# Rows of C by DMA broadcast from device memory in a selective-scan stage

**Profiler page.** The page is one execution under the profiler, slowest core; times in us unless marked ns, Lnnn a source line. Parts: engine busy times, 40 slices in busy tenths (PEclk is TensorE's granted clock), DMA queues, the critical chain, the costliest instruction groups (busy, mean ns, idle before and its releaser), DMA issues.

```text
span 472.4 us, 4221 instructions
## 1 busy us (share of the span) xinstructions
PE 377.8 (80%) x1334; PEld 150.4 (32%) x1334; DVE 349.0 (74%) x335; ACT 251.5 (53%) x296; POOL 264.6 (56%) x142
## 2 busy tenths in 40 slices
PE   0474799548787897978878778888986999999995
PEld 0361353113233242333333233333742222222221
DVE  2996934529888999899999897999665765554543
ACT  2221243987466766668667666684167234434342
POOL 2803200117879989799898987996100443334343
PEclk9976699959699999799999999999999999999998
DMA  9001000100000000000000000000410000000002
GB/s 184 22 16 42 0 1 17 50 1 0 0 1 1 0 0 2 0 0 1 1 0 0 0 0 1 0 1 1 127 41 0 1 0 1 0 0 1 0 0 44
DMA packets 11490, 6.60 MB, mean 14 GB/s; under 512 B 7104, under 2 KB 11200, under 8 KB 11472
## 3 DMA queue, kind: packets, MB, share of 16 engines
q1 hardware_dynamic: 8800, 5.11, 4.3%
q10 hardware_dynamic: 2672, 1.26, 1.4%
HBM read 5.06 MB, written 0.52 MB: 12 GB/s over the span
## 4 chain that ended last, share of the span: by engine, by line
PE 37%; DVE 24%; POOL 21%; ACT 8%; issue 8%; DMA 1%; DVEq 0%; SPq 0%; POOLq 0%; ACTq 0%
POOL arena L350 17%; PE PA L824 13%; DVE arena L1130 9%; PE PB L863 5%; PE PB L751 5%; POOL xnT L361 4%; PE PB L854 2%; DVE dt L1223 2%; PE PB L767 2%; PE PA L671 1%; PE PB L671 1%; DVE PA L1125 1%; PE PA L776 1%; ACT xnT L522 1%; PE PB L744 1%
## 5 line engine op out<-in xcount | busy, mean ns | idle before, releaser
L350 POOL TENSOR_TENSOR arena<-arena 128x1024 f32<-128x1024 f32 x64 | 155.5, 2440 | 29.3 <-DVE arena L1130 17.1
L751 PE MATMUL PB<-arena,cst 128*128 128x512 f32 x252 | 125.8, 623 | 22.3 <-POOL arena L350 22.2
L1130 DVE TENSOR_TENSOR_SCAN arena<-arena,PA 128x1024 f32<-128x1024 f32 x44 | 100.6, 2287 | 7.3 <-ACT arena L509 6.1
L375 POOL TENSOR_TENSOR xnT<-xnT,tmpB 128x512 f32<-128x512 f32 x32 | 40.6, 1269 | 95.1 <-DVE tmpB L1231 95.1
L514 ACT COPY arena<-PB 128x1024 f32<-128x1024 f32 x64 | 64.7, 1010 | 41.8 <-POOL arena L350 24.3
L751 PEld LDWEIGHTS PB<-arena,cst 128*128 128x128 f32 x252 | 47.7, 196 | 71.8 <-issue 33.9
L1125 DVE TENSOR_TENSOR PA<-u,PA 128x1024 f32<-128x1024 f32 x44 | 53.5, 1215 | 18.7 <-PE PA L734 18.7
L1223 DVE TENSOR_TENSOR dt<-dt,PA 128x1024 f32<-128x1024 f32 x24 | 29.3, 1222 | 39.2 <-PE PA L824 20.9
L361 POOL TENSOR_TENSOR xnT<-u,xnT 128x1024 f32<-128x1024 f32 x20 | 47.2, 2360 | 16.4 <-ACT xnT L522 16.4
L824 PE MATMUL PA<-v,u 64*128 64x512 f32 x192 | 54.2, 641 | 0.0
L744 PE MATMUL PB<-bc,sel 96*128 96x512 bf16 x128 | 39.3, 389 | 15.2 <-ACT xnT L522 14.1
(11 more groups left out here) (223 smaller groups left out, 410.1 us busy)
## 6 DMA issues: line engine op xcount, KB each, us to landing
u<-in_w SPq DMA_DIRECT2D x3, 512.0 KB, 5.3
arena<-in_kband ACTq DMA_DIRECT2D x2, 272.0 KB, 7.2
xsb<-in_x SPq DMA_DIRECT2D x2, 256.0 KB, 4.8
row<-in_rows SPq DMA_DIRECT2D x1, 512.0 KB, 5.1
band<-in_w SPq DMA_DIRECT2D x4, 128.0 KB, 2.1
out<-xnT SPq DMA_DIRECT2D x4, 128.0 KB, 2.4
wp<-in_wpack ACTq DMA_DIRECT2D x1, 388.0 KB, 8.2
bc<-v SPq DMA_DIRECT2D x12, 32.0 KB, 1.9
```

Source lines behind the costliest of these rows:

```text
L350: nc.gpsimd.tensor_tensor(prod[:, k, :], hst[:, k, :], csb[:, k, :], ALU.mult).then_inc(s_prod, 1)
L375: nc.gpsimd.tensor_tensor(acc[:, cols], acc[:, cols], tmpB[:, cols], ALU.add).then_inc(s_acc, 1)
L751: last = nc.tensor.matmul(PB[:, HALF + q * BANK:HALF + (q + 1) * BANK], ident, prod[:, k, q * BANK:(q + 1) * BANK], start=False, stop=stop ...
L1130: nc.vector.tensor_tensor_scan(scan_order(hst[:, k, :], d), scan_order(decay, d), scan_order(slot, d), 0.0, ALU.mult, ALU.add).then_inc(s_ ...
```

**Starting point.**

| What | Value |
|---|---|
| Time, median of 3 runs | 474.9 us (474.32 to 476.01) |
| Profiled execution, its time | 474.69 us |
| Profiled execution, its span | 472.4 us |
| Busy: TensorE, VectorE, GpSimd, ScalarE | 377.8, 349.0, 264.6, 251.5 us |
| Chain that ended last, by engine | PE 37%, DVE 24%, POOL 21%, ACT 8%, issue 8% |
| Moved by DMA | 6.60 MB, mean 14 GB/s |

**Task.**

```python
dbc = xs @ x_proj_w.T
dt = softplus(dbc[..., :DT_RANK] @ dt_proj_w.T + dt_proj_b)
Bm = dbc[..., DT_RANK:DT_RANK + D_STATE]
Cm = dbc[..., DT_RANK + D_STATE:]
dA = exp(dt[..., None] * A)
dBu = dt[..., None] * Bm[:, :, None, :] * xs[..., None]
hs = scan(dA, dBu)                                  # h[t] = dA[t] * h[t-1] + dBu[t]
y = einsum('blds,bls->bld', hs, Cm) + xs * Dvec
```

**Patch.** The 32 rows of B and C of each direction are copied to SBUF as one f32 tile (`whole`) and written to a tensor in device memory, `bcd`. For each unit one DMA reads the row of C, 1024 f32 values, 128 times into one of four buffers of `csb`. The two matmuls that spread C and the ScalarE copy of C are gone, with their waits. The splits into bf16 planes now start from the copy in SBUF.

```diff
+        whole = [tmpA[:, BANK:2 * BANK], tmpB[:, BANK:2 * BANK]]
-        csb = arena[:, 6:8, :]
+        csb = [arena[:, 6, :], arena[:, 7, :]] + [ap[:, :, :].rearrange("p b n -> p (b n)") for ap in (v, xsb)]
@@ SyncE
             for d in range(2):
+                sp.wait_ge(s_whole, d + 1)
+                for q in range(4):
+                    sp.dma_start(bass.AP(tensor=bcd.tensor, offset=d * 2 * NS * TOK + q * BANK, ap=[[TOK, 2 * NS], [1, BANK]]),
+                                 whole[d][32 * q:32 * q + 32, :]).then_inc(s_bcd[d], 16)
                 for a in (2, 1, 0):
...
+            for d in range(2):
+                sp.wait_ge(s_bcd[d], 64)
+                for h in range(2):
+                    sp.wait_ge(s_bcs[d][h], 16 * 2 * SPLIT)
+            for m in range(UNITS):
+                ph, s, k = m // NS, m % NS, m % CRING
+                if m >= CRING:
+                    sp.wait_ge(s_prod, m - CRING + 1)
+                at = (ph // 2 * 2 * NS + NS + s) * TOK + (ph % 2) * HALF
+                sp.dma_start(csb[k], bass.AP(tensor=bcd.tensor, offset=at, ap=[[0, P], [1, HALF]])).then_inc(s_cin[k], 16)
@@ GpSimd, product
-                pool.wait_ge(s_cev, m + 1)
+                pool.wait_ge(s_cin[m % CRING], 16 * (m // CRING + 1))
-                nc.gpsimd.tensor_tensor(prod[:, k, :], hst[:, k, :], csb[:, k, :], ALU.mult).then_inc(s_prod, 1)
+                nc.gpsimd.tensor_tensor(prod[:, k, :], hst[:, k, :], csb[m % CRING], ALU.mult).then_inc(s_prod, 1)
@@ ScalarE, state
-                act.wait_ge(s_c, m + 1)
-                if not first:
-                    act.wait_ge(s_prod, m - 1)
-                nc.scalar.copy(csb[:, k, :], PB[:, 0:HALF]).then_inc(s_cev, 1)
@@ TensorE, dtproj
-                        pe.wait_ge(s_split[d], 2)
+                        pe.wait_ge(s_whole, d + 1)
@@ TensorE, spread
-                        pe.wait_ge(s_cev, m)
+                        pe.wait_ge(s_bpc, j)
...
-                if m == 0:
-                    pe.wait_ge(s_z, 2)
-                else:
-                    pe.wait_ge(s_cev, m)
-                for j in shared_from(m):
-                    pe.wait_ge(s_bpc, j + 1)
-                for q in range(2):
-                    last = nc.tensor.matmul(PB[:, q * BANK:(q + 1) * BANK], sel[:, s + NS, :],
-                                            bc[:, d, c0 + q * BANK:c0 + (q + 1) * BANK], start=True, stop=True)
-                last.then_inc(s_c, 1)
@@ VectorE, split_high
-                nc.vector.tensor_copy(planes[d][:, 2, :], src[:, 3 * BANK:4 * BANK]).then_inc(s_split[d], 1)
+                nc.vector.tensor_copy(whole[d], src[:, 3 * BANK:4 * BANK]).then_inc(s_whole, 1)
+                dve.wait_ge(s_whole, d + 1)
+                nc.vector.tensor_copy(planes[d][:, 2, :], whole[d]).then_inc(s_split[d], 1)
                 dve.wait_ge(s_split[d], 1)
-                tt(rest[d], src[:, 3 * BANK:4 * BANK], planes[d][:, 2, :], ALU.subtract).then_inc(s_split[d], 1)
+                tt(rest[d], whole[d], planes[d][:, 2, :], ALU.subtract).then_inc(s_split[d], 1)
```

More of the change, by code:

```diff
@@ L56, with hybrid_block @@
 ROWS = R_CW + 2 * DC * DI
-def hybrid_block(nc, x, consts, wpack, rows, kband, kband3, dtw, w12, w3, out):
+CRING = 4
+def hybrid_block(nc, x, consts, wpack, rows, kband, kband3, dtw, w12, w3, bcd, out):
     with ExitStack() as ctx:
@@ L204, in hybrid_block @@
         s_split = [sem(f"bc_split{d}") for d in range(2)]
+        s_whole = sem("bc_in_sbuf")
+        s_bcd = [sem(f"bc_rows_in_dram{d}") for d in range(2)]
+        s_cin = [sem(f"c_row_{k}") for k in range(CRING)]
         s_bcs = [[sem(f"bc_placed{d}{h}") for h in range(2)] for d in range(2)]
@@ L207, in hybrid_block @@
         s_bp, s_bpc, s_pdb, s_dz = [sem(n) for n in ("b_spread_for_pool", "b_in_sbuf", "dbu_by_pool", "decay_zeroed")]
-        s_b, s_c, s_dA, s_dbu, s_h, s_cev, s_prod, s_sum, s_y = [sem(n) for n in (
-            "b_spread", "c_spread", "decay", "dbu", "scanned", "c_in_sbuf", "hc_product", "state_sum", "y_gated")]
+        s_b, s_dA, s_dbu, s_h, s_prod, s_sum, s_y = [sem(n) for n in (
+            "b_spread", "decay", "dbu", "scanned", "hc_product", "state_sum", "y_gated")]
         s_o, s_t2, s_fsq, s_fv, s_froot, s_xf, s_xfT, s_xfsb, s_xfsb2, s_lgt, s_lgr, s_m21, s_e21, s_disp, s_dT, s_dhi, s_drem, s_dmid, s_dsp = [
@@ L1319 @@
     args = [nc.dram_tensor(k, val.shape, mybir.dt.from_np(val.dtype), kind="ExternalInput").ap() for k, val in arrays.items()]
+    args.append(nc.dram_tensor("bc_rows", (2, 2 * NS, TOK), F32, kind="Internal").ap())
     result = nc.dram_tensor("out", (IMG, CH, HH, WW), F32, kind="ExternalOutput").ap()
```

**Outcome.** The edit cost 1.9% of the run time.

| | before | after |
|---|---|---|
| Median time, 13 runs each | 474.47 us | 481.9 us |
| Lowest to highest | 468.79 to 476.74 us | 477.47 to 485.37 us |
| Profiled execution: time, span | 474.69, 472.4 us | 480.36, 478.6 us |
| Busy: TensorE, VectorE, GpSimd, ScalarE | 377.8, 349.0, 264.6, 251.5 us | 361.6, 348.3, 264.8, 190.8 us |

The kernel is slower: the ratio of the times is 1.0187, with a 95% interval of 1.0144 to 1.0230. Ratios here leave disturbed runs out, so they can differ a little from the quotient of the medians.

The account below looks back on a forecast made before the run. VectorE and GpSimd were taken to bind the scan stage; 5 to 6 us less waiting for B and about 1 for decays, less under 1 of extra copies, net 5 to 6 us, gave 469.5 us, range 460 to 479.

Parts of the forecast that it names:

- VectorE's and GpSimd's work stays as it is.: Scan stage, 104 to 332 us: scans of 2.29 us, products with B 1.22 and with C 2.44 us were to stay unchanged.
- ScalarE's 64.7 us of copies mostly buy nothing.: Scan stage: ScalarE, busy 34.9 of 50 us, is not the limit, so removing its copies gains little.
- the scans' wait for ScalarE's decays: Scan stage: decays come earlier, worth about 1 us of the 6.1 us that scans wait for them.
- The broadcasts hide: Scan stage: 64 broadcasts of 512 KB, 5.1 us each, hide behind four buffers; about 150 GB/s needed, about 270 seems possible.
- The way to be slower that the prediction priced: Scan stage: one-row broadcasts follow only every 4.1 us, 64 take 262 us in place of 228, time about 509 us.
- Between 104 and 132 us, at a clock of 0.76, fewer matmuls help most.: Start of the scan stage, VectorE idle 4.9 of 28 us: the largest help, counted within the 5 to 6 us.
- VectorE waits for B partly because C, and the copy that frees PB, stand before it in TensorE's order, and half of 11 or 12 us comes back.: Scan stage: of VectorE's 18.7 us wait for B, some 7 precede the first unit; some 5 to 6 us return.
- A TensorE that is less busy might also lose clock.: TensorE with fewer matmuls: a possible loss of clock, given no size and no chance of its own; slower overall had 0.21.

**Why the prediction was wrong.**

The main cause: with the 128 matmuls that spread C gone, TensorE lost clock. In the scan stage (104 to 330 us) its mean granted clock fell from 0.96 to 0.90. In the stretches at the lower level (0.50, which is 1.2 of 2.4 GHz) a sum of a product took 3.78 us in place of 1.88 to 1.98, a pair of spreads 1.06 in place of 0.60, and VectorE, which binds the stage together with GpSimd, waited 20.3 us for B in place of 11.3. Eighteen units that ran at 0.83 in place of 1.00 took 71.33 us in place of 64.09, while six that ran at 1.00 in both kernels took 19.76 us in both. From the first scan to the last took 229.6 us in place of 223.3; by the medians the loss is 7.4 us.

Point by point:

- "VectorE's and GpSimd's work stays as it is." Right: scans 2287 ns in both, products with B 1215 and 1216 ns, products with C 155.5 and 155.9 us in total.
- "ScalarE's 64.7 us of copies mostly buy nothing." Right: ScalarE's busy time fell from 251.5 to 190.8 us, and the scans' wait for ScalarE's decays only from 6.1 to 5.4; with the copies gone but the spreads put back, the kernel took 472.42 us, 0.9981 of the time before.
- "The broadcasts hide": right. They landed in 3.7 us each at 126 to 148 GB/s. The kernel before with 64 such transfers beside it took 471.67 us (0.9967), and the changed kernel with only four of them, 60 rows of C left out, still took 482.37 us (1.0223). The way to be slower that the prediction priced, broadcasts that follow each other only every 4.1 us, did not occur: 64 products with their rows of C ran in a stage of 229.6 us, 3.6 us each.
- "Between 104 and 132 us, at a clock of 0.76, fewer matmuls help most." The changed kernel was ahead by 1.3 us there, and not for long: a scan began at 131.91 us after and 133.17 before, the fifth scan behind it at 150.79 and 150.48.
- "VectorE waits for B partly because C, and the copy that frees PB, stand before it in TensorE's order, and half of 11 or 12 us comes back." This is the step that failed, in sign: the wait rose from 11.3 to 20.3 us. C did stand ahead of B in places in the kernel before (a spread of C at 127.36 us took 1.01 us), but B stands behind the sum of an earlier product too. With C gone TensorE waited longer for these products, 55.9 us in place of 22.2. In the changed kernel at full clock a product ended, the sum took 1.98 us, the early B and B 0.6 us each, and VectorE still waited 0.52 us, with no C anywhere. The same six units, at full clock in both kernels, took 19.76 us after and before, so nothing came back there; at half clock the same path, from the start of the sum to VectorE's product with B, took 5.5 us in place of 2.9.
- "A TensorE that is less busy might also lose clock." It was named last, without a time, and not in the sum. It decided the result. A look at the rows would have given it a rough price: the stretch of before at a clock of 0.76 had VectorE idle 4.9 of 28 us, against 3.2 of 50 at 1.00.

That it is these matmuls was shown from both sides: taken out of the kernel before, with the waits that stood with them and nothing else (so that C is left out), they made it 2.05% slower (482.17 us); put back into the changed kernel and read by nobody, they made it as fast as before (472.42 us, 0.9981). That they act by the clock and not by their place in the order: sixty pairs of filler at other places, without the wait that stood with the spreads, brought the clock to 0.98, the wait for B to 9.0 us and the time to 472.33 us (1.0067), while that wait alone left 477.93 us (1.0147) at a clock of 0.94. Over the ten kernels traced, the time from first to last scan follows the clock: 228.2 to 229.6 us at 0.90 to 0.92, 224.2 and 224.9 at 0.94, 219.8 to 224.0 at 0.96 to 0.98. Twenty pairs in either of two places did not restore the time (479.8 and 480.8 us): the clock still fell in some stretches, though in the trace of one place the stage itself took only 224.2 us. Open is how the wait alone raised the clock, why four of the kernels tried lost 2.8 us more behind the scan stage in their traced executions, and whether the 0.7% that sixty pairs leave is more than the spread between runs.

The fall seems to keep itself going; this is read from the trace and was not tried by itself: TensorE idle for 3.35 us until 250.94 us, the next sum at 3.78 us, spreads at half speed, VectorE's product with B late, so the next product of GpSimd late, and TensorE idle again; between 228.72 and 300.05 us eighteen units took 71.33 us, at a clock of 0.83, in place of 64.09 at 1.00. The Trainium skill, "TensorE: Matmul & The Clock Gate", section "HAM oscillation — how this bites in real kernels", describes a kernel whose TensorE falls back to the low clock in every wait and starts the next tile slow; this trace agrees in part: the sum behind the wait of 3.35 us took 3.78 us, but one behind a wait of 2.63 us took 1.98 us.

**What to carry to other kernels.**

Work on TensorE that looks spare can be what holds its clock: before taking matmuls out of a stage, see whether an engine that binds waits for TensorE's other results, and give a lower clock a price from a stretch that has one (here 4.9 of 28 us of VectorE's time idle at 0.76, against 3.2 of 50 at 1.00). To find what a wait is really behind, follow the order of the engine that is waited for in the timeline, and ask what comes to stand there once an instruction is gone; here, with C gone, B still stood behind a sum that waited for its product. When a change takes work off an engine and the time rises, putting that work back unread is a cheap way to see whether the work itself was holding something up.

**What the runs showed of the hardware that was not expected.**

The clock fell behind idle times in the middle of a busy stage, and in a kernel with some filler matmuls also behind an idle time of only 2.40 us, after which a sum took 3.54 us. In the changed kernel an idle time of 2.63 us was followed by a sum of 1.98 us, so the length of the one idle time does not decide it alone. The kernel before is not free of it either: between 190 and 195 us its clock was 0.50.

64 broadcasts, each of one row of 4 KB read 128 times from device memory, ran at 140 to 143 GB/s over the stage beside four busy engines, at a share of 0.40 to 0.42 of the DMA engines' time.

In the changed kernel six of GpSimd's 64 products with C took 3.24 to 3.34 us in place of 2.35, and such a product stands ahead of the slow sum at 250.98 us. Each of the six began 0.16 to 0.29 us behind one of the six products of VectorE in the stage whose operands all lie in SBUF, as in the timeline of after:

```profile
247.52 1.20 DVE L1098 TENSOR_TENSOR u<-dt,xs 128x1024 f32<-128x1024 f32 x1
...
247.69 3.24 POOL L372 TENSOR_TENSOR arena<-arena,xsb 128x1024 f32<-128x1024 f32 x1 [0.55 <-PE PB L759]
```

GpSimd started 0.17 us behind VectorE and took 0.89 us longer than usual, about the 1.03 us that VectorE had left. The Trainium skill, "SBUF — State Buffer", section "SBUF: two separate sides", says that a VectorE instruction with two inputs in SBUF and a GpSimd one that reads SBUF share ports, and that the one that comes second waits; the row agrees.
